# Expert tiles from one sorted list in three phases, single f32 operands for the down projection and for part of the product with V, and another order of the engines' work in an attention head

**Profile.** One profiled execution on the slowest core, in us unless ns is written; L12 is line 12 of the kernel. 1 busy time (PEld: TensorE's weight loads), 2 busy tenths in 40 slices (PEclk: granted clock), 3 DMA queues, 4 the chain that ended last, 5 costly groups with the idle time before them and its releaser, 6 DMA issues.

```text
span 635.2 us, 10706 instructions
## 1 busy us (share of the span) xinstructions
PE 500.7 (79%) x3106; PEld 412.1 (65%) x3106; DVE 502.9 (79%) x1367; ACT 328.7 (52%) x773; POOL 367.8 (58%) x604
## 2 busy tenths in 40 slices
PE   2685888941898899888998787988668898499991
PEld 2654856930666578766686555865667777499991
DVE  8989995998889797879988789898534487367772
ACT  1564557134378575665656567565532443245540
POOL 3105759265446974597657887687630767624731
PEclk9976979965799899898998889998878898799996
DMA  8970122000000000000001000010200211214203
GB/s 317 410 293 1 28 90 79 38 1 0 1 2 1 1 1 2 18 1 2 1 11 33 9 2 1 9 35 9 52 18 4 65 46 31 60 43 118 59 25 100
DMA packets 22329, 32.00 MB, mean 50 GB/s; under 512 B 2781, under 2 KB 19169, under 8 KB 21506
## 3 DMA queue, kind: packets, MB, share of 16 engines
q1 hardware_dynamic: 19778, 27.09, 12.4%
q0 software_dynamic: 2496, 4.24, 2.1%
HBM read 15.41 MB, written 15.78 MB: 49 GB/s over the span
## 4 chain that ended last, share of the span: by engine, by line
PE 39%; DVE 29%; POOL 12%; ACT 10%; issue 6%; DMA 2%; SPq 0%; POOLq 0%; DVEq 0%; ACTq 0%
PE bank L758 5%; PE bank L527 4%; PE bank L909 4%; PE bank L693 3%; ACT probsT_hi L1646 3%; ACT probs L1632 3%; DVE neg_max L1197 3%; PE bank L625 2%; DVE bn_parts L944 2%; POOL sorted_rows L1928 2%; POOL probs L1893 2%; PE bank L913 2%; PE bank L889 2%; DVE z_norm_hn_rows L960 1%; PE bank L776 1%
## 5 line engine op out<-in xcount | busy, mean ns | idle before, releaser
L758 PE MATMUL bank<-kT,q_rope 128*128 128x256 f32 (+3 forms) x256 | 101.4, 493 | 12.4 <-ACT probs L1632 11.1
L1893 POOL TENSOR_SCALAR probs<-probs,inv_sum 128x512 f32<-128x512 f32 (+3 forms) x128 | 65.8, 530 | 58.0 <-DVE inv_sum L1205 58.0
L1632 ACT ACTIVATE probs<-bank,neg_max 128x256 f32<-128x256 f32 (+3 forms) x128 | 67.3, 535 | 41.4 <-DVE neg_max L1197 41.3
L1974 POOL DMA_INDIRECT moe_out<-moe_rows,tile_rows x46 | 45.5, 988 | 71.4 <-DVE moe_rows L1453 65.0
L1215 DVE SCALAR_TENSOR_TENSOR probsT_lo<-bank,kv_scale,probsT_hi 128x512 fp32r<-128x512 f32 (+3 forms) x128 | 65.8, 543 | 26.0 <-ACT probsT_hi L1646 25.7
L1646 ACT ACTIVATE probsT_hi<-bank,kv_scale 128x512 fp32r<-128x512 f32 (+3 forms) x128 | 64.6, 536 | 14.8 <-PE bank L776 14.6
L758 PEld LDWEIGHTS bank<-kT,q_rope 128*128 128x128 f32 x256 | 42.6, 205 | 29.7 <-ACT probs L1632 15.8
L1197 DVE TENSOR_REDUCE neg_max<-bank 128x1 f32<-128x256 f32 (+3 forms) x128 | 56.2, 481 | 1.7 <-PE bank L761 1.5
L909 PE MATMUL bank<-w2T_hi_lo,upT_hi 128*128 x184 | 55.2, 352 | 0.4 <-DVE upT_lo L1446 0.2
L776 PE MATMUL bank<-consts,probs 128*128 128x128 f32 x320 | 46.7, 279 | 9.6 <-POOL probs L1893 9.6
L743 PE MATMUL bank<-xnT_hi,wqT_int 128*128 128x256 f32 x128 | 38.2, 319 | 17.0 <-DVE q_sin L1189 16.8
(11 more groups left out here) (279 smaller groups left out, 1504.1 us busy)
## 6 DMA issues: line engine op xcount, KB each, us to landing
sorted_rows<-h_res SPq DMA_DIRECT2D x9, 975.0 KB, 24.7
raw_odd<-in_raw SPq DMA_DIRECT2D x2, 1792.0 KB, 11.0
tile_rows<-sorted_rows SPq DMA_DIRECT2D x46, 65.0 KB, 1.8
moe_tokens<-moe_out SPq DMA_DIRECT2D x8, 256.0 KB, 3.9
raw_even<-in_raw SPq DMA_DIRECT2D x1, 1792.0 KB, 7.3
raw_even<-in_raw SPq DMA_DIRECT2D x1, 1280.0 KB, 10.2
pack<-in_pack SPq DMA_DIRECT2D x1, 1152.0 KB
x_res<-in_x SPq DMA_DIRECT2D x4, 256.0 KB, 3.8
```

The source lines that it names most:

```text
L758: pe.matmul(bank[bk][:, at:at + w], tok(Qr[:, g % 2, :], qt), kT[:, b % 2, h // REP, 0:w], start=True, stop=False)
L1632: ins = act.activation(EB[:, g % 3, E_AT[qt]:E_AT[qt] + w], bank[bk][:, at:at + w], ACT.Exp, bias=nmx[:, g % 4, qt:qt + 1], accum_out=esum ...
L1893: ins = pool.tensor_scalar(e, e, rinv[:, g % 4, qt:qt + 1], 1.0, ALU.mult, ALU.mult)
L1974: pool.indirect_dma_start(moe_rows, bass.IndirectOffsetOnAxis(HT[:, i % HT_N, ROW_ID:ROW_ID + 1].bitcast(U32), 0), Y[:, i % Y_N, :], None, ...
```

**Timings so far.**

| what | value |
|---|---|
| time, median of 3 runs | 635.86 us (635.44 to 637.86) |
| profiled execution, own time | 636.99 us |
| its span in the profile | 635.2 us |
| TensorE busy | 500.7 us (79%) |
| VectorE busy | 502.9 us (79%) |
| ScalarE busy | 328.7 us (52%) |
| GpSimd busy | 367.8 us (58%) |
| VectorE, low part of the transposed probabilities (L1215), 128 instructions | 65.8 us |
| ScalarE, high part of them (L1646), 128 instructions | 64.6 us |
| VectorE, low part of the up rows (L1446), 46 instructions | 31.7 us |
| TensorE, down products (L909 and L913), 184 instructions of the first | 55.2 us for L909 |

**Task.**

```python
# B=4, S=512, D=128, H=8 heads, KVH=2, E=8 experts, TOPK=2, FFN=448; qgroup: 4-bit rounding
xn = rms(hidden_states, g1)
q, k, v = xn @ qgroup(w_q).T, qgroup(xn @ qgroup(w_k).T), qgroup(xn @ qgroup(w_v).T)
q, k = rope(q), rope(k)
scores = where(causal, q @ k.T / sqrt(HD), NEG)
o = softmax(scores) @ v
h = hidden_states + o @ qgroup(w_o).T
hn = rms(h, g2)
tv, ti = top_k(softmax(hn @ w_gate.T), TOPK)      # two experts for each token
rw = the two weights, normalised
for e in range(E):
    up = silu(hn @ qgroup(w1[e]).T) * (hn @ qgroup(w3[e]).T)
    moe = moe + rw[:, e:e + 1] * (up @ qgroup(w2[e]).T)
return h + moe
```

**Patch.**

- Expert tiles: one list over all tokens, 39 tiles in three phases. Tiles 0 to 7 are taken from the list as it stands after batches 0 and 1, tiles 8 to 16 after batch 2, and the other 22 after batch 3. The table of tiles is made once for each phase and takes over how many tiles of each expert were done before (TP).
- The down projection takes the up rows and W2 in plain f32, so their high and low parts, and the instructions that made them, are gone.
- The product with V stays a high and a low fp32r part for key tiles 0 and 1; for key tiles 2 and 3 it is f32, with one copy on ScalarE, and V is scaled in GpSimd.
- In a head, the transposes are grouped and ordered otherwise, and two groups share a bank; TensorE, VectorE and ScalarE take their parts in another order.
- The routing of the last batch stands at earlier tiles, its rows are sent from tile 7 on, those of batch 2 before tile 0, and the results of all batches are loaded and added after the last tile, on VectorE.

```diff
-GROUPS = ((0, 1), (2, 3))
+PHASES = (((0, 1), 8), ((2,), 17), ((3,), None))
+CAP = B * S
+MT = (2 * CAP + E_ * (P - 1)) // P
...
-PT_BANKS = ((3, ((0, 0),)), (4, ((1, 0), (3, 3 * P))), (2, ((2, 2 * P),)))
+PT_BANKS = ((4, ((2, 0), (3, 2 * P))), (3, ((0, 0),)), (4, ((1, 0),)))
...  # TensorE, transposes of the probabilities
-                if part == 2 and g + LAG >= G:
-                    pe.wait_ge(exp_s, 3 * (G - 1) + 1)
+                if part == 2:
+                    pe.wait_ge(pthi_s, 3 * g + 1)
...  # TensorE, product with V
-                for kt in range(NT):
-                    w = Vint[:, b % 2, kt, h // REP, :]
-                    c = slice(PT_AT[kt], PT_AT[kt] + PT_N[kt])
-                    dst = bank[7][:, S - PT_N[kt]:S]
-                    pe.matmul(dst, w, PTh[:, c], start=(kt == 0), stop=False)
-                    ins = pe.matmul(dst, w, PTl[:, c], start=False, stop=(kt == NT - 1))
+                for kt in (0, 3, 2, 1):
+                    dst = bank[7][:, kt * P:S]
+                    if kt < 2:
+                        pe.wait_ge(ptlo_s, 2 * g + kt + 1)
+                        w = Vint[:, b % 2, kt, h // REP, :]
+                        c = slice(PT_AT[kt], PT_AT[kt] + S - kt * P)
+                        pe.matmul(dst, w, PTh[:, c], start=(kt == 0), stop=False)
+                        ins = pe.matmul(dst, w, PTl[:, c], start=False, stop=(kt == 1))
+                    else:
+                        at = (kt - 2) * 2 * P
+                        pe.matmul(dst, Vq[:, b % 2, kt - 2, h // REP, :], PT[:, at:at + S - kt * P],
+                                  start=False, stop=False)
...  # TensorE, order in a head
-                if g + 1 < G:
-                    q_half(g + 1, 0)
                 if g >= LAG:
                     probs_T(g - LAG, 0)
                     probs_T(g - LAG, 1)
+                if g + 1 < G:
+                    q_half(g + 1, 0)
...  # TensorE, down projection
-                    hi, lo = (a[:, i % 2, c * P:(c + 1) * P] for a in (uT_hi, uT_lo))
-                    w = experts[i] * (EC * 2 * D) + c * 2 * D
...
+                    w = experts[i] * (EC * D) + c * D
+                    ins = pe.matmul(up_bank(i)[:, 0:D], uT[:, i % 2, c * P:(c + 1) * P], W2T[:, bass.ds(w, D)],
+                                    start=(c == 0), stop=(c == EC - 1))
...  # TensorE, the last batch among the tiles
-            POST = {1: lambda: post_H_last(B - 1), 5: lambda: post_T4(B - 1),
-                    6: lambda: post_logits(B - 1), 11: lambda: post_rank(B - 1)}
+            POST = {1: lambda: post_H_last(B - 1), 3: lambda: post_T4(B - 1),
+                    4: lambda: post_logits(B - 1), 8: lambda: post_rank(B - 1)}
             tile_T(0)
-            pe.wait_ge(w2lo_s, W2_USES)
...  # VectorE, order in a head
-                if g >= LAG:
-                    probsT_lo(g - LAG, 0)
-                    probsT_lo(g - LAG, 1)
                 if 1 <= g <= G:
                     inv_sum(g - 1)
                 if g >= LAG:
+                    probsT_lo(g - LAG, 1)
                     probsT_lo(g - LAG, 2)
...
                 if g < G:
-                    row_max(g, 0, 2)
+                    row_max(g, 0, 1)
                 if g + 1 < G:
                     q_cs(g + 1, 1)
                 if g < G:
-                    row_max(g, 2, 3)
+                    row_max(g, 1, 3)
...  # VectorE, among the tiles
-            POST = {1: post_H_last, 6: post_logits, 8: route, 9: pick, 11: slots, 12: lambda b: tile_table(1)}
+            POST = {0: lambda b: tile_table(CLOSES[b - 1]), 1: post_H_last, 4: post_logits, 6: route, 7: pick,
+                    8: slots, 9: lambda b: tile_table(CLOSES[b])}
...  # ScalarE, order in a head
-                for part in range(3):
-                    if g >= LAG:
-                        probsT_hi(g - LAG, part)
-                    if part < 2 and 1 <= g <= G:
-                        exps(g - 1, part + 1, part + 2)
+                if g >= LAG:
+                    probsT_hi(g - LAG, 0)
+                if 1 <= g <= G:
+                    exps(g - 1, 1, 3)
+                if g >= LAG:
+                    probsT_hi(g - LAG, 1)
+                    probsT_hi(g - LAG, 2)
...  # GpSimd, among the tiles
-            POST_X = (8, 9, 10, 18)
-            FINAL = (MG[1].tile0 + 6, MG[1].tile0 + 9)
+            POST_X = (21, 23, 25, 27)
             for i in range(MT):
-                if i == 2:
+                if i == 0:
+                    for t in range(NT):
+                        send(B - 2, t)
                     post_hn(B - 1)
-                for b, at in ((B - 2, 3), (B - 1, 13)):
-                    if at <= i < at + NT:
-                        send(b, i - at)
+                if 7 <= i < 7 + NT:
+                    send(B - 1, i - 7)
```

More of the change, by code:

```diff
@@ L67 @@
 E_W = 10 * P
-PT_AT = [0, 4 * P, 7 * P, 9 * P]
-PT_N = [4 * P, 3 * P, 2 * P, 2 * P]
-PT_W = 11 * P
+PT_AT = [0, 4 * P]
+PT_W = 7 * P
 W2_RANGE_AT = (6, 7, 8, 14, 15, 16, 17)
-GROUPS = ((0, 1), (2, 3))
+PHASES = (((0, 1), 8), ((2,), 17), ((3,), None))
 ROW = D + 2
@@ L82, with __init__ @@
 NO_TOKEN = 65535
[L85 to L93, removed]
+CAP = B * S
+class Phase:
+    def __init__(self, batches, tile0, until):
+        self.batches, self.tile0, self.tiles = batches, tile0, until - tile0
+MT = (2 * CAP + E_ * (P - 1)) // P
+SORT_ROWS = E_ * CAP + (MT - 2 * CAP // P) * P
 MG = []
[L97 to L100, removed]
+for _b, _until in PHASES:
+    _known = 2 * S * (_b[-1] + 1)
+    assert _until is None or _until <= -(-(_known - E_ * (P - 1)) // P)
+    MG.append(Phase(_b, MG[-1].tile0 + MG[-1].tiles if MG else 0, _until or MT))
 MGT = max(_g.tiles for _g in MG)
-GROUP_OF = [_n for _n, _g in enumerate(MG) for _ in range(_g.tiles)]
-B_GROUP = {_b: _n for _n, _g in enumerate(MG) for _b in _g.batches}
+PHASE_OF = [_n for _n, _g in enumerate(MG) for _ in range(_g.tiles)]
+CLOSES = {_g.batches[-1]: _n for _n, _g in enumerate(MG)}
 CHUNKS = []
@@ L301, in block_kernel @@
         sc_s = [sem(f"moe_rows{n}_stored") for n in range(Y_N)]
-        yl_s = [sem(f"moe_tokens{n}_loaded") for n in range(2)]
+        yl_s = [sem(f"moe_tokens{n}_loaded") for n in range(B)]
         const_s, hn2_s = sem("constants_made"), sem("hn_copied")
@@ L343, in block_kernel @@
         w2y_s, w2clip_s, w2deq_s = sem("w2_scaled"), sem("w2_clipped"), sem("w2_dequant")
-        w2t_s, w2s_s, w2hi_s, w2lo_s = sem("w2T_done"), sem("w2T_scaled"), sem("w2T_hi_ready"), sem("w2T_lo_ready")
-        hTt_s, hThi_s, hTlo_s, gate_s, upmm_s, silu_s, up_s, upT_s, uhi_s, ulo_s, y_mm, y_s, fin_s = (sem(n) for n in
+        w2t_s, w2s_s = sem("w2T_done"), sem("w2T_ready")
+        hTt_s, hThi_s, hTlo_s, gate_s, upmm_s, silu_s, up_s, upT_s, uT_s, y_mm, y_s, fin_s = (sem(n) for n in
             ("tile_hnT_done", "tile_hnT_hi_ready", "tile_hnT_lo_ready", "gate_done", "up_done", "silu_ready",
-             "up_ready", "upT_done", "upT_hi_ready", "upT_lo_ready", "down_done", "moe_row_ready", "final_ready"))
+             "up_ready", "upT_done", "upT_ready", "down_done", "moe_row_ready", "final_ready"))
         def ended(g, r):
@@ L479, in load_results @@
             def load_results(b):
[L480 to L484, removed]
                 for k in range(2):
-                    sp.dma_start(YL[:, b % 2, k, :, :], tokens[b, :, k, :, :]).then_inc(yl_s[b % 2], 16)
+                    sp.dma_start(YL[:, b, k, :, :], tokens[b, :, k, :, :]).then_inc(yl_s[b], 16)
             def store_out(b):
@@ L512, in _ @@
                 sp.dma_start(HT[:, i % HT_N, :], sorted_rows[bass.ds(row, P), :]).then_inc(ht_s[CHUNK_OF[i][0] % HT_SEMS], 16)
[L514 to L519, removed]
+            for n in range(Y_N):
+                sp.wait_ge(sc_s[n], 16 * len(range(n, MT, Y_N)))
+            for b in range(B):
+                load_results(b)
+            for b in range(B):
+                store_out(b)
             sp.wait_ge(out_s, 16 * B)
@@ L718, in post_rank @@
             def post_rank(b):
-                first = b == MG[B_GROUP[b]].batches[0]
                 pe.wait_ge(rw_s, b + 1)
@@ L727, in post_rank @@
                     pe.matmul(bank[6][:, n * E_:w], ONES[:, :], picked[:, 0:w - n * E_], start=False, stop=False)
-                ins = pe.matmul(bank[6][:, 0:w], ONES[:, :], SEEN[:, 0 if first else b, :].unsqueeze(1)
+                ins = pe.matmul(bank[6][:, 0:w], ONES[:, :], SEEN[:, b, :].unsqueeze(1)
                                 .to_broadcast([P, NT, E_]), start=False, stop=True)
-                if b == MG[B_GROUP[b]].batches[-1]:
+                if b in CLOSES:
                     ins = pe.matmul(bank[6][:, w:w + E_], ONES[:, :], SEEN[:, b + 1, :], start=True, stop=True)
@@ L904, in down @@
             def down(i):
-                pe.wait_ge(ulo_s, i + 1)
+                pe.wait_ge(uT_s, i + 1)
+                if i == 0:
+                    pe.wait_ge(w2s_s, W2_USES)
                 for c in range(EC):
```

(102 more changed lines are left out.)

79 lines of the change are left out of this document (22 added, 57 removed).

**After the run.** The kernel now needs 5.4% less time.

The change took the kernel from 636.86 us (median of 4 runs, 635.44 to 637.94) to 603.09 us (median of 4, 598.49 to 604.7): a ratio of 0.9459 with a 95% interval of 0.94 to 0.9519, 33.8 us less. The profiled execution took 601.95 us and its span is 600.1 us.

A forecast was written before the change was run, and what follows sets the result against it. In the heads neither VectorE (305.05 of 350 us) nor TensorE (288.70) alone was the bound; in expert tiles VectorE was not. Sum: 635.9 - 12 - 5 - 17.5 - 4 + 4 = 601.4 us; predicted 601, between 588 and 617.

The forecast's parts named there:

- The down projection: Expert tiles: four f32 products take 0.91 us against 1.00 us, so 0.1 us a tile and 4 us in all.
- Heads: Attention heads, 80 to 430 us: dropping the low part of three of ten blocks a head gains 12 us.
- the forecast's 20 us: Attention heads: at most about 20 us of VectorE's 65.8 us for low parts go.
- The W2 pass ahead of the first tile: Before the first tile, GpSimd's split of W2, lasting until 468.3 us, vanishes; counted as 5 us gained.
- Seven tiles fewer: Expert tiles: at about 2.5 us a tile with its share of transposes, seven fewer gain 17.5 us.
- VectorE is not the bound there: Expert tiles: the low part of the up rows leaves VectorE, which was said not to bound that stretch.
- The gap ahead of the last tiles: Ahead of the second sorted list: the gap stays, as routing comes three tiles earlier but its tiles start six earlier.
- The end: After the last tile: token rows of four batches are loaded, not two, which took 4.54 us; adds 4 us.
- The way to the other side: Heads' new order costs 1.2 us in each of 32, plus a 10 us gap before tile 8: 645 us; slower 0.02.

**Why the prediction was right in its sum and wrong in several of its terms.**

The forecast was 601 us and the time is 603.09 us. In the profiled executions 30.3 of the 35.1 us gained lie between the first products of the first and the last expert tile (145.9 us before, 115.7 us after). The main cause of the gain is that fewer tiles, 39 in place of 46, are worked through, together with an earlier routing of the last batch, without which they would wait longer for its rows. With seven empty tiles added at the end, the new kernel took 618.25 us, 15.2 us more. With the old high and low down projection put back it took 612.13 us, 9.0 us more, with the old heads 611.75 us, 8.7 us more, and with the later routing 606.26 us, 3.2 us more.

These four prices add up to 36.1 us, not 33.8, and they hold only next to the other parts. On the old kernel the earlier routing alone brought 15.1 us (637.6 to 622.5 us). From there to the new kernel it is 19.4 us, of which the down projection and the heads, at the prices above, take 17.7 us. Counted in that order hardly 2 us are left for the fewer tiles, since with them the wait comes back. So the tiles and the routing are one gain, and their shares depend on which is counted first.

The forecast got near by terms that erred both ways, and that they cancelled is luck. The down projection and its W2 pass, for one, were counted as 4 and 5 us, and together they are worth 9.0 us, but neither in the size nor in the place that the forecast gave them.

- **Heads, 12 us forecast, 8.7 us measured.** The size that failed is the share of VectorE's relief that the heads would hand on. In the time of the heads as a whole, 31 periods from one head's eviction (ScalarE's copy of its result) to the next, it is 6.4 us (285.6 to 279.2 us), and up to 9.3 us against other traces with the same new heads. Between 80 and 430 us VectorE's busy time fell from 305.05 to 281.21 us, a relief larger than the forecast's 20 us. But TensorE was busy for 244.20 of the 285.60 us from the first to the last head's eviction before, and for 242.82 of 279.20 us after: it had as much to do as ever, and at 87% it is the busier engine there. With only the order of work in a head put back, the same heads took 280.3 us, so at least 5.3 us came without the new order. Whether they came from the instructions that VectorE and ScalarE lost or from the new banks, and which handover sets a head's period, was not isolated.
- **The W2 pass ahead of the first tile, 5 us forecast, about 2 us measured.** The step that failed is to take the pass for a stretch of its own behind the heads. The first gate product (the first product of a tile) came 3.0 us behind the last head's eviction both with the pass (461.5 to 464.51 us) and without it (458.7 to 461.71 us). Without the pass the chain goes from that eviction through the copies that make the first tile rows' high and low parts, and these end no earlier. The pass costs among the last heads instead, where its instructions stand on ScalarE and GpSimd: the last two periods took 19.3 us with it and 17.0 to 18.0 us without it.
- **Seven tiles fewer, 17.5 us forecast.** The size holds where TensorE is the bound: seven empty tiles made the last stretch 17.8 us longer, 2.54 us each. In the whole time they were worth 15.2 us. Six of the seven tiles that went had stood ahead of the wait for the last rows, where what they are worth depends on that wait.
- **The down projection, 4 us forecast, about 7 us measured, with the W2 pass 9.0 us.** TensorE's part was right in kind (0.89 us a tile after 1.00), and in the last stretch of 23 intervals between tiles the old form cost just 1.1 us. What failed is "VectorE is not the bound there". In the first 14 tiles, where VectorE also routes the last batch, the old form cost 7.0 us (53.99 against 47.04 us), with 8.9 us more work on VectorE. TensorE's waits for VectorE grew by 3.0 us, and it was busy for 3.9 us more, at a granted clock (the share of its full clock that it was given) of 0.91 in place of 0.97. That the waits brought the lower clock is likely but not shown.
- **The gap ahead of the last tiles stays, as forecast.** TensorE waited 8.3 us for the rows before and 7.9 us after. Six fewer tiles stand ahead of it, and the routing comes earlier to match. On the old kernel the earlier routing alone took the time to 622.5 us, because there 21 tiles stand ahead of the rows' first use and cover the routing. On the new one, where only 15 stand there, the routing put back three tiles later made the wait 15.6 us and the stretch from the first tile to the end 5.8 us longer. So the two parts don't add: the new kernel spends the earlier routing on having fewer tiles to wait behind.
- **The end, 4 us more forecast, 3.4 us measured.** From the last gate product to the end it is 22.73 us in place of 19.35 us, with eight loads of results in place of four after the last store.
- **The way to the other side did not come.** It had the new order cost 1.2 us in each of 32 heads and a second gap of 10 us ahead of tile 8. With the old order put back the new kernel took 604.7 us, no less than 603.09 us, and no such gap shows. Its 645 us do not follow from its own terms either: 32 times 1.2 us and 10 us on top of the forecast are 650 us, and 662 us if the 12 us of gain are lost as well.

What stands ahead of the new kernel's wait is seen in the timeline of GpSimd (a send of rows is the scatter to sorted_rows, a store the one to moe_out):

```profile
498.21 0.97 POOL L1912 DMA_INDIRECT sorted_rows<-z_norm_hn_rows,slot  x1 [0.30 <-issue]
499.49 0.95 POOL L1912 DMA_INDIRECT sorted_rows<-z_norm_hn_rows,slot  x1 [0.30 <-issue]
500.75 0.99 POOL L1950 DMA_INDIRECT moe_out<-moe_rows,tile_rows  x1 [0.30 <-issue]
...
510.98 0.95 POOL L1912 DMA_INDIRECT sorted_rows<-z_norm_hn_rows,slot  x1 [0.30 <-issue]
512.24 1.00 POOL L1950 DMA_INDIRECT moe_out<-moe_rows,tile_rows  x1 [0.30 <-issue]
```

The slots of the last batch are there at 496.7 us. Eight sends and the stores between them then follow each other every 1.3 us from 498.21 to about 512 us. The four loads of tile rows are issued after that, from 513.98 us on, and TensorE goes on at 519.23 us. So routing, sends and loads all stand in the wait, and no run here changed the sends or the loads alone. The Trainium skill says in "GPSIMD Engine Reference", section "Key points", that GpSimd is the only engine for indirect DMAs; in this trace all 71 of them (32 and 39) are on it.

**What to carry to other kernels.**

When a list of work waits for a late result, count how much ready work stands ahead of it: work saved there turns into waiting unless the result comes as much earlier. An instruction taken off an engine that is idle on average can still pay where that engine has a second task for a while, so read the busy time of that stretch and not of the steady one. A term on the chain of waits is worth its length only down to the next wait that ends at the same point: the W2 pass, counted at 5 us, was worth about 2. When two parts act on one wait, a run that puts back one of them gives a price that holds only next to the other; try each part from both ends. And take the spread of identical code from several traces before reading a difference of 1 or 2 us: here the same heads took 276.3 to 279.2 us.

**What the runs showed of the hardware.**

A wait of TensorE costs more than its length. Behind the 7.9 us wait of the new kernel TensorE's clock was granted at 0.50, the 1.2 GHz level, for over 2 us (a window from where the products start again: its stretch and length, busy time and instructions of TensorE, its weight loads, VectorE, ScalarE and GpSimd, granted clock, DMA share, GB/s):

```profile
519.20:521.50 2.30, 2.27 (x8) 2.01 (x9) 0.00 (x0) 0.00 (x0) 0.00 (x0) 0.50 0.25 65
```

In the old kernel the next tile behind its wait took 4.29 us in place of 2.4, so 8.3 us of waiting cost about 10 us. Without the wait, in the old kernel with the earlier routing, the same two tiles took 10.7 us less. The Trainium skill tells of this in "TensorE: Matmul & The Clock Gate", section "HAM oscillation — how this bites in real kernels": work behind a long wait for a DMA starts at the low clock. The trace agrees, with its 0.50. Four f32 products of 128 columns took 0.89 us where four pairs of fp32r products of 256 and 128 columns took 1.00 us, so at this size plain f32 was no dearer on TensorE than these high and low parts.
